# Embedding bags on one core: VectorE parts four table chunks instead of three, and two schedules move

## The diff under test

Chunk 5 passes from TensorE and ScalarE to VectorE. VectorE's cuts move from stages 6, 9, 12 to 6, 8, 10, 12. The gathered tiles of odd tables are summed at stages 2 and 9 instead of 3 and 11. The cleaning of the pooled sums moves from stage 10 to 11, and with it the store, from 11 to 12.

```diff
-PARTED_AT = {0: 9, 2: 16, 4: 24, 5: 29}
-
-PARTED_BY_VECTOR = {6: 1, 9: 3, 12: 6}
-
-ADDS = (0, 4, 13), (3, 11)
+PARTED_AT = {0: 9, 2: 16, 4: 24}
+
+PARTED_BY_VECTOR = {6: 1, 8: 3, 10: 5, 12: 6}
+
+ADDS = (0, 4, 13), (2, 9)
 FIRST_ADD = 2, 8
-READ_FIRST, READ_SECOND, CLEAN = 1, CHUNKS + 1, CHUNKS + 3
+READ_FIRST, READ_SECOND, CLEAN = 1, CHUNKS + 1, CHUNKS + 4
```

## What the kernel has to compute

```python
B, F, V, L, E = (512, 32, 12500, 20, 64)
flat = tables.reshape(F * V, E)                    # float32
emb = flat[ids + arange(F)[None, :, None] * V]     # ids: (B, F, L)
mask = arange(L) < lengths[..., None]              # lengths 0 to 20
out = einsum('bfle,bfl->bfe', emb, mask)           # sum of the first lengths[b, f] rows
return nan_to_num(out.reshape(B, F * E))
```

## The kernel as it stood

| what | before |
|---|---|
| time, median of three | 1183.79 us |
| profiled execution: its time, its span | 1187.43 us, 1185.4 us |
| granted TensorE clock, mean | 0.979 |
| busy: TensorE, VectorE, ScalarE, GpSimd | 1087.5, 991.9, 829.1, 541.1 us |
| busy in 320 to 420 us: TensorE, VectorE | 98.77, 94.05 us |
| busy in 620 to 720 us: TensorE, VectorE | 76.43, 70.12 us |
| chain that ended last, share by engine | DMA 37%, PE 21%, issue 20%, POOL 8%, POOLq 6% |
| one table (14 stages), starts of the first counts 421.47 and 470.62 us | 49.15 us |
| the 40 sums of gathered tiles: VectorE idle just before them | 51.4 us, in 5 waits |
| the same: first and last start | 171.3 and 973.8 us |

### Profiler output for the unedited kernel

How to read it: one execution, slowest core, us unless ns; L and a number is a source line. 1 busy time by engine, 2 the same in 40 slices (tenths; PEclk the granted TensorE clock), 3 DMA queues, 4 the chain that set the end, 5 groups by cost and what they waited for, 6 DMA issues and landing times.

```text
span 1185.4 us, 31751 instructions
## 1 busy us (share of the span) xinstructions
PE 1087.5 (92%) x10873; PEld 956.6 (81%) x10873; DVE 991.9 (84%) x2692; ACT 829.1 (70%) x1233; POOL 541.1 (46%) x519
## 2 busy tenths in 40 slices
PE   3599999999999999999796599999898799999996
PEld 1288888888888888888685488888787688888886
DVE  9978798989999999999694698999786799788780
ACT  3478777787777877878584478778586578778780
POOL 3865564555656546555545555545556631000000
PEclk9999999999999999999899799999899899999998
DMA  5423324334253452533423333524143222313210
GB/s 199 165 61 99 95 74 147 106 111 145 72 168 91 126 155 60 148 111 105 126 86 102 89 96 119 159 57 146 40 110 85 65 66 66 95 34 94 67 51 5
DMA packets 63916, 118.38 MB, mean 100 GB/s; under 512 B 30120, under 2 KB 31742, under 8 KB 63840
## 3 DMA queue, kind: packets, MB, share of 16 engines
q1 hardware_dynamic: 46608, 102.19, 27.7%
q0 software_dynamic: 16032, 15.00, 6.2%
q10 hardware_dynamic: 1200, 0.50, 0.2%
HBM read 87.19 MB, written 4.62 MB: 77 GB/s over the span
## 4 chain that ended last, share of the span: by engine, by line
DMA 37%; PE 21%; issue 20%; POOL 8%; POOLq 6%; ACT 1%; DVE 0%; DVEq 0%
DMA rows<-tables,row_now 36%; PE sums L525 15%; POOL rows L427 6%; PE pairs L515 4%; POOLq L417 3%; POOLq L416 2%; PE rest L543 1%; POOL out_gathered L437 1%; POOLq L422 1%; POOLq L425 1%; ACT table L482 0%; POOLq L426 0%; DVE gathered L800 0%; DMA out_gathered<-gathered,place_now 0%; ACT counts L470 0%
## 5 line engine op out<-in xcount | busy, mean ns | idle before, releaser
L525 PE MATMUL sums<-table,counts 128*128 128x192 bf16 x8624 | 894.1, 248 | 0.0
L470 ACT ACTIVATE counts<-pairs 128x588 int16<-128x588 f32 (+1 forms) x968 | 619.7, 651 | 301.8 <-PE pairs L515 296.5
L525 PEld LDWEIGHTS sums<-table,counts 128*128 128x128 fp8e3 x8624 | 764.4, 96 | 51.2 <-issue 0.2
L427 POOL DMA_INDIRECT rows<-tables,row_now x413 | 446.6, 1081 | 385.8 <-DMA rows<-tables,row_now 233.3
L742 DVE TENSOR_SCALAR onehot_j<-ramp,j_of,worth 128x296 bf16<-128x296 f16 x1848 | 538.9, 355 | 0.0
L515 PE MATMUL pairs<-onehot_j,onehot_p 128*128 128x294 bf16 x1892 | 402.6, 293 | 76.7 <-DVE onehot_j L742 57.2
L515 PEld LDWEIGHTS pairs<-onehot_j,onehot_p 128*128 128x128 bf16 x1892 | 176.1, 97 | 140.4 <-DVE onehot_j L742 57.6
L740 DVE TENSOR_TENSOR onehot_p<-ramp,p_of 128x768 bf16<-128x768 f16 x308 | 169.5, 550 | 108.4 <-PE pairs L515 101.9
L800 DVE TENSOR_REDUCE gathered<-rows 128x64 f32<-128x1280 f32 x40 | 94.3, 2357 | 51.4 <-issue 51.4
L543 PE MATMUL rest<-table,minus_eye 128*128 128x448 bf16 x352 | 100.4, 366 | 3.9 <-ACT rest L478 1.8
L482 ACT ACTIVATE table<-rest 128x896 f32<-128x896 f32 x88 | 80.8, 918 | 15.4 <-PE rest L543 7.2
(11 more groups left out here) (68 smaller groups left out, 79.8 us busy)
## 6 DMA issues: line engine op xcount, KB each, us to landing
table<-tables SPq DMA_DIRECT2D x154, 448.0 KB, 3.4
rows<-zeros SPq DMA_DIRECT2D x40, 640.0 KB, 3.9
rows<-tables,row_now POOLq DMA_INDIRECT x413
out_counted<-pooled SPq DMA_DIRECT2D x132, 21.0 KB
rows<-lookup_ids SPq DMA_DIRECT2D x1, 903.0 KB, 8.3
rows<-lookup_lengths SPq DMA_DIRECT2D x1, 903.0 KB, 9.9
out_counted<-pooled SPq DMA_DIRECT2D x44, 1.0 KB
sorted_records<-records,rank POOLq DMA_INDIRECT x40
```

The source lines that it names most:

```text
L427: nc.gpsimd.indirect_dma_start(out=rows[:, k, l * E:(l + 1) * E], out_offset=None, in_=table_rows, in_offset=bass.IndirectOffsetOnAxis(ap= ...
L470: nc.scalar.activation(dst, src, ACT.Copy).then_inc(counts_saved, 1)
L525: last = nc.tensor.matmul(sums[h][:, k * PARTS * E:(k + 1) * PARTS * E], counts[h][:, j, :, k], parts[:, :, j, :, 1], start=(j == 0 and k ...
```

## A guess before measuring

GpSimd's gather DMAs were taken to bound the kernel until VectorE's add at 921.73 us, then TensorE; -3.9 us for shorter tables and +3.5 us for one more stage gave -0.4 us: 1183.5 us, 8 in 10 between 1178 and 1191.

## Timing with the edit

New time over old: 1.0080, so slower.

| what | before | after |
|---|---|---|
| time, median of 15 runs each | 1187.94 us (1181.61 to 1191.25) | 1196.64 us (1190.81 to 1203.71) |
| ratio to the kernel before | | 1.0080 (95%: 1.0058 to 1.0102) |
| profiled execution: its time, its span | 1187.43, 1185.4 us | 1195.61, 1193.6 us |
| granted TensorE clock, mean | 0.979 | 0.974 |
| busy: TensorE, VectorE | 1087.5, 991.9 us | 1073.9, 1033.5 us |

The kernel became slower by 0.80%, 9.5 us in the mean of the 15 runs each (the medians differ by 8.7 us). TensorE and ScalarE have less to do, VectorE has more, and GpSimd, whose instructions nobody changed, is busy 29.9 us longer.

A forecast was written before the change was run, and what follows sets the result against it.

The forecast's parts named there:

- the shorter tables: Behind the late tile: 4.8 tables remain, each 0.8 us shorter as TensorE loses chunk 5's matmuls, -3.9 us.
- GpSimd binds, and gains in front of the late tile are lost: Up to VectorE's add at 921.73 us GpSimd's gather DMAs bind; table work gained there becomes longer waits.
- The gathers should deliver it at the same time: The late tile, of table 17 stage 3, was to arrive from GpSimd's gathers no earlier or later than before.
- the strongest way to slower: VectorE's schedule or fp32 work slows gathers 1%, 9 us; TensorE waits 3 us: 1196 us; over 1% slower 0.09.
- The terms behind the late sum: After the last late gathered tile: shorter tables -3.9 us and one more stage of table work +3.5 us, sum -0.4 us.
- One more stage: The late tile is asked for at stage 2, so one more stage of table work lies behind it: +3.5 us.
- The needed 2.75 us just fits: VectorE needs 1.95 + 0.8 us more a table, against 2.4 to 3.1 us of waits from 225 to 520 us.
- The time for the case that the gathers do not bind: If gathers did not bind at all, TensorE's 17.5 us over 22 tables would give 1166 us; over 1% faster 0.06.

## Afterwards

### Why the prediction was wrong

It said 1183.5 us, no change (-0.4 us), within 1178 to 1191 us. The kernel before has a median of 1187.94 us over more runs, against the 1183.79 us that the forecast started from, which is 4 us of the miss of 13. The rest is the change, which cost 9.5 us in the mean instead of giving 0.4 us (ratio 1.0080, 1.0058 to 1.0102).

**Main cause: the end hangs on GpSimd's order of work, and the moved sums act on it.** VectorE waits before every fourth sum of gathered tiles until GpSimd has stored four earlier sums, and up to the last such wait GpSimd itself never waits for VectorE's sums (0.3 us idle before each of 36 stores). Moving only the sums of odd tables from stages 3 and 11 to 2 and 9, in the kernel before, cost 7.5 us of the 9.5 (ratio 1.0063, 1.0039 to 1.0087); moving them back in the changed kernel left 1.0019. The last late sum is asked for one stage earlier, at a time that GpSimd fixes, so one stage more lies behind it: 56.1 us instead of 52.1 from there to the last sum. This part the prediction had. Some 3.5 us of the 7.5 lie in front of that sum, and these it had not. With the sums moved alone the gather instructions of the profiled execution took 7.6 us more, and the last store landed in 3.56 us instead of 2.12; why an earlier sum does this was not separated, and stays open.

The chunk itself accounts for the other 2 us (9.5 less 7.5; with the sums put back, 2.3 us, -2 to 6.5). As the shorter tables give back 3.5 us behind the last sum, it should cost some 5.5 us in front. That is an estimate from differences of measured times, each uncertain by about 3 to 4 us; that it is the contention named below fits, but is not shown.

**"GpSimd binds, and gains in front of the late tile are lost"** was right. With at most ten gathers a tile the kernel before took 1135.75 us and had no long wait; with VectorE's subtractions on all four chunks replaced by reductions of one input and the same length, the changed kernel fell from 1196.64 to 1175.19 us.

**"The gathers should deliver it at the same time"** is the step that failed: the prediction put a late tile of gathered rows at the same time as before, a term of nothing in front of the last late sum. That sum began at 930.50 us instead of 921.73 us, 8.8 us later, while behind it the change gave 0.6 us. The step was wrong in two ways:

- What is waited for is not the tile. `add_rows` waits at every fourth tile for `gathered_stored`, the store of the sums whose slots it overwrites, and GpSimd issues that store behind the gathers of two further tiles. The chain showed it, a DMA into `out_gathered` at 918.25 us right before the sum. Issuing the stores one tile earlier made the changed kernel 12 us faster (ratio 0.9976). By itself this error would not have moved the forecast, as the store, too, comes at GpSimd's pace.
- GpSimd's time was taken as independent of VectorE. An indirect DMA instruction of GpSimd took 1.00 us with no subtraction beside it and up to 2.09 us beside an fp32 subtraction with two SBUF inputs; the 413 gathers took 26.6 us more with the change, of which shorter idle times between them took up 19.9 us. By the Trainium skill (SBUF — State Buffer, "Who interferes with whom") a VectorE instruction with two SBUF inputs contends with a GpSimd instruction that reads SBUF, and a `tensor_reduce` does not on trn2. The runs agree: 127 gathers that met subtractions took 1.39 us on average, 123 that met reductions of the same length 1.03 us. The prediction named this as the strongest way to slower (1196 us), and gave over 1% slower only 0.09.

How much of the 9.5 us that contention makes is smaller than its instruction time suggests, and not resolved for one chunk: doubling the subtractions of one chunk in the kernel before gave 1.0022 (0.9993 to 1.0052), and taking the second input from chunk 5 in the changed kernel 1.0067 instead of 1.0080. For all four chunks together it is 1.8%, 21 us. By the medians one chunk gave 1.5 us, less than a quarter of that, but its interval reaches to some 6 us, so whether the effect grows faster than the number of chunks is open.

**The terms behind the late sum** held. One more stage was put at +3.5 us and measured 4.0 us. The shorter tables were put at -3.9 us over 4.8 tables; behind the last sum, over the last 3.7 tables, it was 3.5 us (211.6 to 208.1). The sum was put at -0.4 us and is -0.6 us (263.7 to 263.1). The close agreement is in part luck: a table became 0.95 us shorter, not 0.8, but only behind the last sum, where VectorE has no tiles left to add.

**"The needed 2.75 us just fits" VectorE's spare time** was too hopeful; this was the time VectorE would need for the added chunk and to keep up with the shorter tables. With at most ten gathers a tile, where GpSimd gates nothing, the change brought 4.9 us instead of 17.5 us. Of those, 3.5 us come behind the last sum, where VectorE has no more tiles to add; over the 18 tables in front of it only 1.6 us came (last sum at 920.75 instead of 922.33 us), and between the first sum and the last nothing (751.5 against 751.1 us). TensorE's weight loads waited 36.4 us for one-hots instead of 17.7 us, in pieces of at most 0.7 us, which the busy share of TensorE hardly shows. So VectorE's fullness took most of the gain, but it did not by itself make the kernel slower.

**The time for the case that the gathers do not bind, 17.5 us less (1166 us),** fails by the same number: with at most ten gathers a tile the change brought 4.9 us.

### What to carry to other kernels

When a chain on one engine's queue fixes the end, read which semaphore its last link releases, and where that link stands in the queue's program order; here a store stood behind two tiles of gathers and looked like late data. A schedule that asks for the late item a stage sooner pays a whole stage, if the item does not come sooner. Before work goes to VectorE beside GpSimd's indirect DMAs, look at a gather's length with and without such an instruction beside it, and count the small waits of the weight loads, too, before spare time is called enough.

### What the runs showed of the hardware

- GpSimd's indirect DMA instruction: 1.00 us beside a one-input sum and the start of a 16-bit comparison, 1.54 to 2.09 us beside a two-input fp32 subtraction of 1.02 to 1.09 us (1.39 us on average over 127), 1.03 us on average beside a one-input reduction of 1.08 us.
- 21 us more instruction time in 413 such gathers (one chunk cut twice) went with 2.6 us (-0.8 to 6.2) of the kernel's time, as their waits for rows fell with it: 233.3 to 219.7 us.
- The last store before the late sum took 2.12 or 2.13 us to land in the three kernels with all gathers that sum the tiles of odd tables at stages 3 and 11, and 2.68 to 3.90 us (3.09 in the kernel after) in the five that sum them at 2 and 9; this was seen at one place of one execution each, and its cause was not tried.
